# Graph attention with a layer norm: one quarter of a scatter as one-hot products, and the entry into the main loop reordered

**Trace summary.** How to read it: one execution, slowest core, us unless ns; L and a number is a source line. 1 busy time by engine, 2 the same in 40 slices (tenths; PEclk the granted TensorE clock), 3 DMA queues, 4 the chain that set the end, 5 groups by cost and what they waited for, 6 DMA issues and landing times.

```text
span 303.2 us, 5509 instructions
## 1 busy us (share of the span) xinstructions
PE 269.3 (89%) x1876; PEld 156.7 (52%) x1876; DVE 217.4 (72%) x333; ACT 197.5 (65%) x264; POOL 85.7 (28%) x95
## 2 busy tenths in 40 slices
PE   8794669987989999999998999999999618999995
PEld 3493427333434554555553445444444203999995
DVE  0698698998398999998949689898797700052264
ACT  1499467899888998896789697977888430000001
POOL 6502387778234476200000000074000072000000
PEclk9955577999779999999999999999999975999999
DMA  5000699896323355400000000011000064101111
GB/s 170 2 2 1 168 333 314 290 358 186 92 88 126 94 155 156 147 0 2 0 2 0 0 0 2 0 35 38 0 1 2 0 182 120 46 2 35 37 37 35
DMA packets 13942, 24.68 MB, mean 81 GB/s; under 512 B 1760, under 2 KB 8288, under 8 KB 13920
## 3 DMA queue, kind: packets, MB, share of 16 engines
q0 software_dynamic: 5632, 18.88, 19.3%
q1 hardware_dynamic: 8288, 5.50, 6.3%
HBM read 21.23 MB, written 3.15 MB: 80 GB/s over the span
## 4 chain that ended last, share of the span: by engine, by line
PE 62%; ACT 9%; DVE 6%; POOL 5%; issue 4%; DMA 3%; ACTq 1%; POOLq 0%
PE ps L545 25%; PE ps L576 9%; PE ps L622 9%; PE ps L624 4%; PE ps L570 4%; POOL A L331 4%; PE ps L556 2%; PE ps L539 2%; DMA A<-adjT,perm 2%; PE ps L373 2%; DVE stage L1104 2%; ACT A L694 1%; ACT stage L782 1%; DVE stage L1108 1%; POOL d_b L352 1%
## 5 line engine op out<-in xcount | busy, mean ns | idle before, releaser
L545 PE MATMUL ps<-A,D 128*128 x372 | 88.8, 388 | 0.2
L545 PEld LDWEIGHTS ps<-A,D 128*128 x372 | 36.5, 98 | 41.8 <-issue 10.2
L1104 DVE SCALAR_TENSOR_TENSOR stage<-ps,stage 128x1024 f32<-128x1024 f32 (+1 forms) x33 | 39.2, 1188 | 13.6 <-ACT stage L794 13.4
L352 POOL DMA_INDIRECT d_b<-crow,ranku x16 | 17.5, 1091 | 111.0 <-DVE crow L1122 72.8
L782 ACT ACTIVATE stage<-ps 128x1024 f32<-128x1024 f32 (+1 forms) x33 | 32.8, 994 | 21.0 <-PE ps L556 20.9
L331 POOL DMA_INDIRECT A<-adjT,perm x31 | 35.5, 1144 | 35.1 <-DVE A L217 20.8
L1108 DVE SCALAR_TENSOR_TENSOR stage<-rrow,cfloor,stage 128x1024 f32<-128x1024 f32 (+1 forms) x33 | 41.3, 1252 | 1.3
L622 PE MATMUL ps<-D,A 128*128 128x256 f16 x240 | 39.7, 273 | 0.0
L624 PE MATMUL ps<-D,A 128*128 128x128 f16 x240 | 39.7, 219 | 0.0
L217 DVE SCALAR_TENSOR_TENSOR A<-A,ecol 128x1024 f16<-128x1024 f32 x31 | 39.1, 1294 | 0.4
L576 PE MATMUL ps<-stage,xws 128*128 128x512 f32 x76 | 36.9, 608 | 1.8 <-DVE stage L1108 1.8
(11 more groups left out here) (226 smaller groups left out, 398.6 us busy)
## 6 DMA issues: line engine op xcount, KB each, us to landing
tmp<-xT SPq DMA_DIRECT2D x4, 256.0 KB, 4.1
d_xw<-stage SPq DMA_DIRECT2D x1, 1024.0 KB, 5.1
D<-d_b SPq DMA_DIRECT2D x4, 256.0 KB, 3.8
out<-crow SPq DMA_DIRECT2D x3, 256.0 KB, 2.3
A<-adjT,perm POOLq DMA_INDIRECT x31, 5.4
xws<-d_xw,perm POOLq DMA_INDIRECT x16, 3.6
d_b<-crow,ranku POOLq DMA_INDIRECT x16, 2.8
out<-crow SPq DMA_DIRECT2D x1, 128.0 KB, 1.8
```

Source lines behind the costliest of these rows:

```text
L545: nc.tensor.matmul(num[bank + c], D[:, d, bass.ds(slot, 1), :], A[:, h, bass.ds(k, 1), a, c * W:(c + 1) * W], start=False, stop=False, ski ...
L1104: V.scalar_tensor_tensor(L, num_of(t), 1.0 / 256, L, ALU.mult, ALU.mult).then_inc(S["num_read"], 1)
```

**Starting point.**

| quantity | value |
|---|---|
| median of 3 runs | 306.67 us (304.76 to 308.78) |
| the profiled execution, its own time | 304.92 us |
| its span in the trace | 303.2 us |
| TensorE, VectorE, ScalarE, GpSimd busy | 89%, 72%, 65%, 28% of the span |
| products of H, 240 pairs (L622 and L624) | 39.7 us |
| first item of the loop to start, first product of H, last product of H | 75.65, 256.95, 299.68 us |

**Computes.**

```python
# x 2048x128, adj 2048x2048 (sparse, about 0.4% filled, with the diagonal), W 128x128, a 1x256
XW  = X @ W
s_col, s_row = XW @ a[0, :128], XW @ a[0, 128:]
den = exp(leaky_relu(s_row[:, None] + s_col[None, :], 0.01))
num = A @ den
att = where(num != 0, den / num, 0)
H   = A @ (att @ XW)            # B = att @ XW is the tensor that the change moves
out = layernorm(X + H)
```

**Change tried.**

- The rows of the last 4 blocks of B (512 nodes) are no longer scattered. Zeros are scattered to their places, early. Each of these 4 blocks gets a one-hot matrix of 128 nodes x 2048 places (VectorE compares a ramp with `ranku`), and 64 products of 128x128 with 128x256 put their rows in order into the 8 banks of PSUM; VectorE then adds them to what the loads brought, in 16 operations.
- The loads of `d_b` wait for 12 scatters of data in place of 16. There are 5 of them, of 2, 2, 4, 4 and 4 blocks.
- The first part of H has 2 blocks in place of 4, and there are 7 parts in place of 6.
- TensorE gets idle products between the last transposes (2, 2 and 4 of them) in place of 14 after the scatters.
- At the entry into the loop VectorE copies c's row, after ScalarE's third batch of logs; TensorE waits for it before the third item's sums, not before the first item; ScalarE's exponential of r's row moves behind the first item; 10 idle products follow the first item.

```diff
-PARTS = ((0, 4), (4, 4), (8, 4), (12, 2), (14, 1), (15, 1))
+PARTS = ((4, 2), (6, 2), (8, 4), (0, 4), (12, 2), (14, 1), (15, 1))
+BACK = ((0, 2), (2, 2), (4, 4), (8, 4), (12, 4))
+MOVED = 3 * NB // 4
...
+        late_ramp = E[:, :, :].rearrange("p b r -> p (b r)")
+        late_rank = rest[:, MOVED:NB]
+        late_hot = [tmp[:, 0:H].bitcast(F16), tmp[:, H:N].bitcast(F16), spare[:, :].bitcast(F16), wgt[:, :]]
...
-            sp.wait_ge(S["b_out"], 16 * (NB - 2))
-            sp.wait_ge(S["b_late"], 32)
-            for g in range(4):
-                sp.dma_start(B16[:, 4 * g:4 * g + 4, :, :].rearrange("p b d f -> p b (d f)"),
-                             d_b.rearrange("(b p) f -> p b f", p=P)[:, 4 * g:4 * g + 4, :]).then_inc(S[f"b_in{g}"], 16)
+            sp.wait_ge(S["b_zero"], 16 * (NB - MOVED))
+            sp.wait_ge(S["num_ready"], LAST)
+            sp.wait_ge(S["b_out"], 16 * MOVED)
+            for g, (b, n) in enumerate(BACK):
+                sp.dma_start(B16[:, b:b + n, :, :].rearrange("p b d f -> p b (d f)"),
+                             d_b.rearrange("(b p) f -> p b f", p=P)[:, b:b + n, :]).then_inc(S[f"b_in{g}"], 16)
...
+            def scatter(b, rows, done):
...
+            pool.wait_ge(S["b_lo"], 1)
+            for b in range(NB // 2):
+                scatter(b, Bn[:, b, :, :], "b_out")
+            nc.gpsimd.memset(Bn[:, MOVED, :, :], 0.0).then_inc(S["zero_sb"], 1)
+            pool.wait_ge(S["zero_sb"], 1)
+            for b in range(MOVED, NB):
+                scatter(b, Bn[:, MOVED, :, :], "b_zero")
+            pool.wait_ge(S["bt_added"], added_upto(FULL - 2))
+            nc.gpsimd.iota(late_ramp, pattern=[[1, N]], base=0, channel_multiplier=0,
+                           allow_small_or_imprecise_dtypes=True).then_inc(S["late_ramp"], 1)
+            pool.wait_ge(S["b_lo"], 2)
+            for b in range(NB // 2, MOVED):
+                scatter(b, Bn[:, b, :, :], "b_out")
...
+        def late_rows(k):
+            return ps[:, (2 + k // 2) % 8, k % 2 * 2 * P:(k % 2 + 1) * 2 * P]
...
-            pe.wait_ge(S["crow_sb"], 1)
             pe.wait_ge(S["d_lo"], 2)
...
                 add_num(t)
+                if t == 0:
+                    keep_warm(10, 2)
+                if t == 1:
+                    pe.wait_ge(S["crow_sb"], 2)
...
             add_bt(LAST - 2)
+            keep_warm(2, 2)
...
             add_bt(LAST - 1)
+            keep_warm(2, 2)
...
-            pe.wait_ge(S["b_out"], 16 * (NB - 2))
-            keep_warm(14, 2)
+            keep_warm(4, 2)
+            pe.wait_ge(S["b_lo"], 3)
+            pe.wait_ge(S["late_hots"], NB - MOVED)
+            pe.wait_ge(S["num_read"], LAST)
+            for k in range(NB):
+                to = late_rows(k)
+                for b in range(MOVED, NB):
+                    mm = nc.tensor.matmul(to, late_hot[b - MOVED][:, k * P:(k + 1) * P], Bn[:, b, :, :].rearrange("p d f -> p (d f)"),
+                                          start=(k % 2 == 0 and b == MOVED), stop=(k % 2 == 1 and b == NB - 1), skip_group_check=True)
+                if k % 2:
+                    mm.then_inc(S["p_late"], 1)
...
-                for k0 in range(0, NB, 4 if b0 == 0 else NB):
-                    if b0 == 0:
-                        pe.wait_ge(S[f"b_in{k0 // 4}"], 16)
+                for k0, kn in (BACK if b0 == PARTS[0][0] else ((0, NB),)):
+                    if b0 == PARTS[0][0]:
+                        pe.wait_ge(S["b_added"], k0 + kn)
...
-            nc.scalar.copy(crow[:, :], crow_ps).then_inc(S["crow_sb"], 1)
-            act.wait_ge(S["crow_sb"], 1)
...
             den_logs(2)
             den_exps(2)
-            exp_row(0)
...
                 if t == 0:
+                    exp_row(0)
...
+            dve.wait_ge(S["d_z"], BATCH[2][1])
+            for c in range(2):
+                V.tensor_copy(crow[:, c * H:(c + 1) * H], ps[:, 4 + 2 * c:6 + 2 * c, :].rearrange("p c w -> p (c w)")).then_inc(S["crow_sb"], 1)
             den_halves(2)
...
+            def late_hots(i0, i1):
+                if i0 == 0:
+                    V.tensor_copy(late_rank, ranku[:, MOVED:NB]).then_inc(S["late_rank"], 1)
...
+                for i in range(i0, i1):
+                    V.tensor_scalar(late_hot[i], late_ramp, late_rank[:, i:i + 1], None, ALU.is_equal).then_inc(S["late_hots"], 1)
...
                 if t == LAST - 1:
+                    late_hots(0, 2)
                     bt_back(2)
...
             b_low(2)
+            late_hots(2, NB - MOVED)
             b_low(3)
+            for g, (b, n) in enumerate(BACK):
+                dve.wait_ge(S[f"b_in{g}"], 16)
+                for k in range(b, b + n):
+                    dve.wait_ge(S["p_late"], k // 2 + 1)
+                    to = B16[:, k, :, :].rearrange("p d f -> p (d f)")
+                    V.tensor_tensor(to, to, late_rows(k), ALU.add).then_inc(S["b_added"], 1)
```

More of the change, by code:

```diff
@@ L198, in graph_attention_layernorm @@
         bt = [ps[:, NC + c, :] for c in range(NC)]
-        names = """b_late warm_sb p_rst rst_sb slot_hot p_slot in_w in_x0 in_x1 in_x2 in_x3 in_ws in_c p_wa wa_sb p_row p_col r_even r_odd rcol_sb ccol_sb p_xw xw_sb xw_out
+        names = """warm_sb p_rst rst_sb slot_hot p_slot in_w in_x0 in_x1 in_x2 in_x3 in_ws in_c p_wa wa_sb p_row p_col r_even r_odd rcol_sb ccol_sb p_xw xw_sb xw_out
             const ramp flags flags_used flags_sum own vals_r vals_c pv where low_places far hots_act hots_c tot tot_sb upto cmp_lohi p_lohi cmp_slots p_slots hots p_place perm_r perm_c rs_ready cs_ready thr hot p_pre top p_top rowtop cmax crow_t crow_sb
@@ L204, in graph_attention_layernorm @@
             capped floors er sq_done ln_done exp_done num_read att_ready p_columns turned p_sums2 xw_hi xw_lo att_hi att_hi2 att_lo bt_added bt_sb bt3_sb b_t b_sb bt0_sb b_t0 b0_sb b_out
-            b_lo b_in0 b_in1 b_in2 b_in3 h x_in var std y_ready stored""".split()
+            b_lo b_in0 b_in1 b_in2 b_in3 b_in4 b_zero zero_sb late_ramp late_rank late_hots p_late b_added h x_in var std y_ready stored""".split()
         names += [f"g{i}" for i in range(NB)] + [f"xws_in{i}" for i in range(NB // XG)]
@@ L347, in _ @@
                     in_offset=bass.IndirectOffsetOnAxis(ap=perm[:, 1, 2, b:b + 1], axis=0)).then_inc(S[f"xws_in{b // XG}"], 16)
-            for b in range(NB):
-                if b % 4 == 0 and b != 4:
-                    pool.wait_ge(S["b_lo"], max(b // 4, 1))
+            def scatter(b, rows, done):
                 nc.gpsimd.indirect_dma_start(
                     out=d_b, out_offset=bass.IndirectOffsetOnAxis(ap=ranku[:, b:b + 1], axis=0),
-                    in_=Bn[:, b, :, :].rearrange("p d f -> p (d f)"), in_offset=None).then_inc(S["b_out" if b < NB - 2 else "b_late"], 16)
+                    in_=rows.rearrange("p d f -> p (d f)"), in_offset=None).then_inc(S[done], 16)
+            pool.wait_ge(S["b_lo"], 1)
[11 more added lines that the diff above has]
+                scatter(b, Bn[:, b, :, :], "b_out")
         def h_block(b):
@@ L627, in _ @@
             for b0, n in PARTS:
-                for k0 in range(0, NB, 4 if b0 == 0 else NB):
-                    if b0 == 0:
-                        pe.wait_ge(S[f"b_in{k0 // 4}"], 16)
+                for k0, kn in (BACK if b0 == PARTS[0][0] else ((0, NB),)):
+                    if b0 == PARTS[0][0]:
+                        pe.wait_ge(S["b_added"], k0 + kn)
                     for i in range(b0, b0 + n):
                         if i == NB - 1:
-                            pe.wait_ge(S["var"], 1)
+                            pe.wait_ge(S["var"], 4)
                             pe.wait_ge(S["x_in"], 16)
-                        for k in range(k0, k0 + (4 if b0 == 0 else NB)):
+                        for k in range(k0, k0 + kn):
                             mm = add_h(i, k)
@@ L683, in weights @@
                     act.wait_ge(S["d_lo"], g + 2)
+                    act.wait_ge(S["crow_sb"], 2)
                 for j in range(4):
@@ L712, in den_logs @@
                 z, _, s1 = batch(i)
-                c_row = crow if i >= 2 else crow_ps
+                c_row = crow if i > 2 else crow_ps
                 if i > 2:
                     act.wait_ge(S["w_lo"], i - 1)
+                    act.wait_ge(S["crow_sb"], 2)
                 for s in range(BATCH[i][0], s1):
@@ L771, in b_out @@
                 act.wait_ge(S["b_t"], c - 1)
+                if c == 3:
+                    act.wait_ge(S["b_zero"], 16 * (NB - MOVED))
                 nc.scalar.copy(Bn[:, 4 * c:4 * c + 4, 0, :], bt[c - 2].rearrange("p (b f) -> p b f", f=FEAT)).then_inc(S["b_sb"], 1)
@@ L1075, in b_low @@
                                 ALU.subtract).then_inc(S["b_lo"], 1)
+            def late_hots(i0, i1):
+                if i0 == 0:
+                    V.tensor_copy(late_rank, ranku[:, MOVED:NB]).then_inc(S["late_rank"], 1)
+                    dve.wait_ge(S["late_rank"], 1)
+                    dve.wait_ge(S["bt_added"], added_upto(FULL - 2))
```

(11 more changed lines are left out.)

**Forecast.** The prediction took GpSimd's scatters and the load behind them to bound the end before H, and TensorE from H on. Tail 3.6 plus entry 1.7 made 5.3 us, 306.67 to 301.3 us, range 298 to 305.

**After the run.** The kernel now needs 0.8% less time.

The change takes 303.78 us (median of 22 runs, 301.52 to 308.07) against 306.25 us before (22 runs, 303.65 to 308.79); the ratio is 0.992, 95% interval 0.9896 to 0.9944. That is 2.5 us, where 5.3 were forecast.

What follows compares the result with a forecast made beforehand.

Steps and rivals of the forecast that it cites:

- the tail: From the split of B's last quarter into the start of H: taking four scatters off the path wins 3.6 us.
- the entry into the loop: At the loop's start: ScalarE loses the 1.86 us copy to an idle VectorE, and the loop starts about 1.7 us earlier.
- the queue of scatters: Before H: GpSimd's scatters, 1.27 us apart, and the load behind them set the end from 245.4 to 256.95 us.
- TensorE keeps its clock: Before H: idle products should hold the clock up through the one-hot products, at half there before.
- the 64 products: Before H: one-hot products on TensorE from 245.5 us, 0.11 us each, 7.0 us together.
- Loads 5.1 us earlier: Before H: B's loads wait for the twelfth scatter, not the sixteenth, and go out at 248.7 us.
- Stalls in the first part of H: At H's start: its first part waits behind VectorE's 16 adds and ends at 258.5 us; 0.7 us of stalls.
- 0.4 us for a slow clock at the start of H before: At H's start: a further 0.4 us won since TensorE's clock is already up.
- The 0.5 us that I charged for making the one-hot matrices: Before H: making these matrices on VectorE may delay the transposes by about 0.5 us.
- the loop starts earlier: At the entry: TensorE's first item no longer waits for the copy's end at 74.1, so the loop shifts about 1.7 us.
- The rival that I priced: Half clock in the one-hot products: 14 us, H near 260, about 312 us in all; slower by over 2%: 0.07.

Runs made afterwards that it cites:

- the tail's part alone: The change with its entry into the loop put back to the old one, against the kernel before: 303.94 us, ratio 0.9947.
- the new entry alone: The kernel before with only the new entry into the loop: 304.90 us, ratio 0.9972; with the hold on the gathers 303.14 us, ratio 0.9919.

**Why the prediction was wrong.**

The direction was right, the size not: 5.3 us were forecast, 3.6 from the tail (the scatters, the one-hot products and the start of H) and 1.7 from the entry into the loop, and 2.5 us came (303.78 against 306.25 us, ratio 0.992, 0.9896 to 0.9944). **The change gains because four scatters no longer stand ahead of the loads of B, which takes 2.1 us off the tail in the traces (1.6 us by the time of the kernel with the tail's part alone); its new entry into the loop gave some 0.9 us, not clear of nothing, since the loop gets going when TensorE and ScalarE are past pauses that come with GpSimd's early gathers, and not when c's row is copied.**

The tail. It is measured from the start of the first late scatter to the start of the last block of H: 53.6 to 54.0 us in four traces with the old tail (mean 53.8), 50.8 to 52.5 us in eight with the new (mean 51.6). Its three pieces, on average: from the first late scatter to the loads 11.23 us before and 7.26 now, from the loads to the first product of H 2.9 and 3.4, from there to the last block 39.6 and 41.0. That the end is set there by the queue of scatters was right, and that TensorE keeps its clock: its granted clock was 1.00 of 2.4 GHz in the one-hot products, 0.50 in this place before, and the 64 products took 7.2 us, for which 7.0 were forecast. These terms were off:

- Loads 5.1 us earlier: they went out 4.0 us earlier. The twelfth scatter shares the DMA engines with the load of x (1 MB), which the sixteenth did not: from its start to the loads 3.0 to 3.5 us, against 2.3 us before. With x's load put behind the loads of B that fell to 2.31 us. Another 0.3 us is the first late scatter, 1.24 us on GpSimd in place of 0.97. I took a scatter's time to landing on quiet DMA engines for its time on busy ones.
- Stalls in the first part of H: 0.7 us forecast. The 240 pairs at 0.165 us are 39.6 us, and before the stretch from the first product to the last block took just that; with the change it took 40.6 to 41.6 us, 1.0 to 2.0 us more. I had counted the adds (0.34 us each, 0.35 forecast) as one row without holes, but they stand behind five loads that land apart, and TensorE waits for whole groups of two and four. With four blocks in the first part, in the order of the adds, the stretch was 40.06 us and the tail 50.4 us. The first product of H comes another 0.5 us later behind the loads than before.
- 0.4 us for a slow clock at the start of H before: there was nothing to win, by the same 39.6 us; the granted clock was back at 1.00 from 257 us on, where H starts. The 0.5 us that I charged for making the one-hot matrices did not occur either: from VectorE's reading of the last item to the first late scatter it is 2.48 us in both kernels. VectorE makes two of them ahead of the last item (1.42 us for two) and the others between the last two splits, where it would wait.

The entry. The forecast took ScalarE's copy of c's row (1.86 us) off the path and shifted the whole loop by 1.7 us. TensorE did enter the loop at 74.06 us in place of 75.65, in the trace where nothing held it up. The step that failed is "the loop starts earlier": the first item can't end without the sums, and ScalarE took them up at 76.0 to 80.5 us in the traces without a hold on the gathers that have the new entry (77.0 with the old entry and the new tail, 74.1 in the kernel before). In four of the traces without a hold TensorE pauses first, for up to 4.6 us between products that wait for nothing; in four others ScalarE takes up the sums 2.0 to 4.5 us after they are ready. The trace names no engine of the core that they waited for. They come while the early gathers' DMA traffic is on, and where ScalarE pauses by itself it goes on near the end of that traffic, up to 1.2 us ahead of its last packet: traffic until the slice from 76.0 to 76.4 us and ScalarE at 76.02 in one trace, until about 77 and ScalarE at 77.04 in another. Holding back the last third of GpSimd's early gathers (in one kernel, all but the first sixth) until the sums are done moved the take-up to 71.7 to 74.3 us in all eight traces with a hold. With such a hold from the fifth pair on the change took 299.13 us and the kernel before 302.39; where it was set from the second pair on, the gathers ran later, the pause came back in the loop (6.45 us on ScalarE), and the kernel took 307.88 us.

With the pauses out of the way the traces show no gain from the entry: from the sums' take-up to the third item 17.61 us with the old entry and 17.6 to 18.1 with the new. The times leave room for little: with the hold the new entry alone took 303.14 us, against 302.39 for the kernel before, and the tail alone 300.35 against 299.13 for the whole change, one pair against the entry and one for it, both within the noise. What bounds this stretch is not the copy: ScalarE saves 1.86 us there, but the second item then waits for VectorE, which copies the row (2.36 us) before it finishes the third batch of D. Without the hold the new entry may be worth something: alone it took 0.9 us off (ratio 0.9972, 0.9934 to 1.0009). What it is worth is in the ten idle products, and not in the copy. Without them the change took 305.31 us, ratio 0.9998: after a late start TensorE stands idle (from 78 to 82 us it is busy for 0.9 of 4 us), the granted clock then falls (0.50 from 83 to 85 us), and the second item's twelve products take 4.45 us in place of 2.75. The old entry pays the same: 4.41 us with the tail alone. With the hold and without the idle products they took 2.78 us.

The rival that I priced, a clock at half through the one-hot products, did not happen. In one of the two traces of the change, though, that of the longest run, the first item and part of the ten idle products did run at the half rate after a late start (granted clock 0.50 from 76 to 84 us, after TensorE's pauses), and the stretch to the third item was 20.57 us long in place of 17.6.

What stays open is what the pauses are. The larger of the profile's two queues of kind "instruction" moves 15 packets with 0.25 MB in the kernel before, some 16 KiB each. By the Trainium skill ("Runtime: NRT & Kernel Launch", Instruction fetch mechanics) an engine's instructions are refilled in blocks of 16 KiB by a DMA queue of its own, and this is mostly hidden; the trace agrees with the size of the blocks on this queue. A refill that queues behind the gathers is the idea at hand, and the traces speak against it: none of these packets starts between 66 and 82 us in any trace without a hold, so none lands where a pause ends. Whether the profile records every engine's refills is not shown. Nor do the runs separate the gathers' DMA traffic from GpSimd's own work of issuing them, since the hold moves both. And traffic alone is not enough: in the kernel before it went on until 78.3 us and ScalarE was not late, and in the kernel held from the second pair on ScalarE's pause ended at 86.56 us in the midst of it.

**What to carry to other kernels.**

When a transfer is moved earlier, look at what else is on the DMA engines at its new time: here 1 MB of x held the loads up by 0.9 us. Before crediting a shorter path on one engine, check what the other engines wait for at the same place, and whether the trace names a releaser at all; a wait with none, which comes and goes between executions while gathers are on their way, is worth an experiment that holds the gathers back for a few microseconds: it gave 1% here (ratio 0.982 in place of 0.992), about as much as the change itself. Let the order of products follow the order in which their inputs become ready, with more work per input than the producer needs for it: that took the tail from 51.6 to 50.4 us in the traces, though the times of whole runs don't show it clear of the noise.

**What was not expected of the hardware.**

- Holding four of GpSimd's gathers for a few microseconds took the ratio of the change from 0.992 to 0.982, and the kernel before to 0.9895 of itself. The runs drew together, though there are fewer of them: 22 of the change within 6.5 us and 6 with the hold within 2.4, 14 of the kernel before within 7.1 us and 9 with the hold within 3.1.
- An indirect scatter of 128 rows of 512 bytes: 1.27 us from one to the next on GpSimd, and 2.3 us from the last one's start to the load that waits for it on quiet DMA engines, 3.0 to 3.5 us beside a load of 1 MB.
- A comparison of 2048 fp16 values per partition with one number, fp16 out, took VectorE 0.75 us, and two in a row 1.42; an add of 256 columns, one operand from PSUM and fp16 out, 0.34 us from one to the next.
